# First group of the attention maxima: split into bf16 parts ahead of the turn, moved by one transfer

**Trace summary.** One profiled execution on the slowest core, in us unless ns is written; L12 is line 12 of the kernel. 1 busy time (PEld: TensorE's weight loads), 2 busy tenths in 40 slices (PEclk: granted clock), 3 DMA queues, 4 the chain that ended last, 5 costly groups with the idle time before them and its releaser, 6 DMA issues.

```text
span 338.8 us, 6677 instructions; the slowest of 8 cores (336.2 to 338.8 us)
## 1 busy us (share of the span) xinstructions
PE 323.0 (95%) x2381; PEld 154.8 (46%) x2381; DVE 289.1 (85%) x516; ACT 239.6 (71%) x369; POOL 160.4 (47%) x146
## 2 busy tenths in 40 slices
PE   7878899999999999999999999998999999999996
PEld 2233534432333333333355443453556566667583
DVE  2678899999987989998898979899986789999954
ACT  1443756475867589997997989696998866657651
POOL 3633347600005013654768396956117658847810
PEclk9999999999999999999999999999999999999999
DMA  5477438000016610010330033000640032000001
GB/s 141 90 100 104 57 60 117 21 0 0 5 8 117 72 49 3 1 49 0 88 72 1 4 78 80 0 3 1 153 96 4 3 87 54 2 0 3 33 32 62
DMA packets 16615, 15.66 MB, mean 46 GB/s; under 512 B 6590, under 2 KB 13126, under 8 KB 16582
## 3 DMA queue, kind: packets, MB, share of 16 engines
q1 hardware_dynamic: 15960, 15.14, 22.6%
q10 hardware_dynamic: 622, 0.10, 0.3%
HBM read 1.76 MB, written 1.05 MB: 8 GB/s over the span
## 4 chain that ended last, share of the span: by engine, by line
PE 61%; DVE 25%; issue 4%; DMA 3%; SPq 3%; POOL 3%; ACT 1%; ACTq 0%; DVEq 0%; POOLq 0%
PE o_ps L1193 15%; PE st L1177 12%; DVE mx_half L1462 11%; PE mxs L1154 10%; DVE dw L1491 7%; PE misc L1041 6%; PE misc L1009 3%; POOL dw L930 3%; DMA bq<-in_L_conv_b_proj 2%; PE misc L1154 1%; PE misc L1003 1%; DMA q_stack<-dw 1%; SPq L782 1%; SPq L779 1%; PE mxs L1146 1%
## 5 line engine op out<-in xcount | busy, mean ns | idle before, releaser
L930 POOL TENSOR_TENSOR dw<-dw,dw_product 128x448 f32<-128x448 f32 (+3 forms) x102 | 121.4, 1203 | 95.7 <-ACT dw_product L1332 82.7
L1462 DVE TENSOR_REDUCE mx_half<-mxs 128x1 f32<-128x512 f32 x216 | 140.1, 680 | 20.2 <-PE mxs L1154 12.6
L1278 ACT ACTIVATE probs<-st 128x1024 f32<-128x1024 f32 x86 | 85.7, 1025 | 28.4 <-PE st L1177 27.3
L1154 PE MATMUL mxs<-k_stack,q_stack 96*128 96x512 bf16 x209 | 75.4, 383 | 5.1 <-DVE mx_half L1462 2.2
L1491 DVE SCALAR_TENSOR_TENSOR dw<-padded,w_dw_sb,dw 128x448 f32<-128x448 f32 (+3 forms) x98 | 76.2, 810 | 3.2 <-POOL dw L930 2.8
L1177 PE MATMUL st<-q_stack,k_stack 99*128 99x256 bf16 (+1 forms) x352 | 73.7, 321 | 0.3 <-ACT probs L1278 0.3
L1332 ACT ACTIVATE dw_product<-padded,w_dw_sb 128x448 f32<-128x448 f32 (+3 forms) x102 | 64.5, 662 | 5.1 <-POOL dw L930 4.8
L1154 PEld LDWEIGHTS mxs<-k_stack,q_stack 96*128 96x128 bf16 x209 | 19.4, 97 | 63.0 <-DVE mx_half L1462 44.2
L1193 PE MATMUL o_ps<-probs,v_sb 128*32 128x256 f32 (+1 forms) x480 | 45.8, 479 | 0.0
L1177 PEld LDWEIGHTS st<-q_stack,k_stack 99*128 99x128 bf16 x352 | 33.0, 98 | 25.7 <-issue 6.8
L1278 ACT ACTIVATE l_raw<-st 128x1024 f32<-128x1024 f32 x21 | 21.5, 1024 | 7.0 <-PE st L1177 6.2
(11 more groups left out here) (241 smaller groups left out, 388.6 us busy)
## 6 DMA issues: line engine op xcount, KB each, us to landing
k_stack<-dw SPq DMA_DIRECT2D x24, 128.0 KB, 4.7
q_stack<-dw SPq DMA_DIRECT2D x48, 64.0 KB, 3.3
k_stack<-padded SPq DMA_DIRECT2D x32, 81.0 KB, 2.1
k_stack<-padded SPq DMA_DIRECT2D x16, 126.0 KB, 2.3
k_stack<-padded SPq DMA_DIRECT2D x16, 72.0 KB, 2.1
x_all<-in_x SPq DMA_DIRECT2D x4, 256.0 KB, 5.5
out<-x_all SPq DMA_DIRECT2D x3, 256.0 KB, 2.0
q_stack<-mx_part SPq DMA_DIRECT2D x18, 2.0 KB
```

Source lines behind the costliest of these rows:

```text
L930: pool.tensor_tensor(acc, acc, dw_product[:, adds % PRODUCTS, 0:n], ALU.add).then_inc(pool_adds, 1)
L1154: pe.matmul(banks[COUNT.bank[step]], q_stack[0:STACK, hf, h, queried], k_stack[0:STACK, b, h, half(kh)], start=True, stop=True).then_inc(m ...
L1278: act.activation(probs_of(s, i), st[:, heads, :], ACT.Exp, scale=SCALE).then_inc(probs_ready, 1)
L1462: dve.tensor_reduce(mx_half[:, g % 2, at, kh:kh + 1], banks[COUNT.bank[step]], AX.X, ALU.max).then_inc(mx_taken, 1)
```

**Starting point.**

- time, median of 3: 340.46 us (339.23 to 340.85)
- the profiled execution's own time: 340.55 us
- its span on the slowest core: 338.8 us (all cores 336.2 to 338.8)
- TensorE busy: 323.0 us, 95%
- VectorE busy: 289.1 us, 85%
- ScalarE busy: 239.6 us, 71%
- GpSimd busy: 160.4 us, 47%
- chain that ended last: PE 61%, DVE 25%, issue 4%, DMA 3%, SPq 3%, POOL 3%
- granted TensorE clock: full in all 40 slices

**Task.**

```python
def L0(x, W_proj, b_proj, W_out, b_out):
    xs = x.reshape(b, c, s).transpose(0, 2, 1)           # s = 1024
    qkv = (xs @ W_proj + b_proj).reshape(b, s, 8, 48)
    q, k, v = jnp.split(qkv, 3, axis=-1)
    w = softmax(jnp.einsum('bshd,bthd->bsth', q, k) * 0.25, axis=2)
    res = jnp.einsum('bsth,bthd->bshd', w, v).reshape(b, s, 128)
    return (res @ W_out + b_out + xs)                    # back to b, c, h, w

def L1(x, w_qkv, w_dw, w_pw, w_proj):
    qkv = conv1x1(x, w_qkv)
    agg = conv(conv(qkv, w_dw, 5x5 depthwise), w_pw, groups=48)
    q, k, v = heads(relu, relu, id)(concatenate([qkv, agg]))
    vk = einsum('bhdn,bhen->bhde', pad_ones(v), k)
    out = einsum('bhde,bhen->bhdn', vk, q)
    return x + conv1x1(out[:, :, :-1] / (out[:, :, -1:] + 1e-15), w_proj)
```

**Modification.** For the first group alone, VectorE splits the 128 x 8 columns of maxima (`mx_col`) into three bf16 parts before they are turned. TensorE turns all three parts at once with a bf16 identity, 12 rows of 256, VectorE copies these rows into `first_rows`, and one transfer moves the three rows into `q_stack`. The other groups go as before, and their semaphores count one group less. The bf16 identity is made once on VectorE near the start. `SCHEDULE` is changed with it, in the front and in nearly every slot up to the end; its front and first slots are shown.

```diff
@@ -144,6 +144,11 @@
     return QUAD * width(g) // 128
 
 
+def row_transfers(g):
+
+    return sum(PARTS if x else 1 for x in range(g % 2, g + 1, 2))
+
+
 def turned_rows(g):
 
     return QB if width(g) == HALF else QUAD
...
 
 SCHEDULE = """
 # Front.
-warm*8 load_x.0 warm kf.0.0 qf.0.0 k.0.0 mx*3 k.0.1 mx*3 load_bias kf.0.1 mx*3 fills.0 load_x.1 mx*2 q.0.0 mx*2
-load_stack.0.0.k mx warm mx*2 v.0.0 load_stack.0.0.0 mxT.0.0 v.0.1 q.0.1 warm mx warm mx*2 warm mx*2 mx_rows.0 warm
-mx*2
+load_x.0 warm*5 load_bias warm*2 kf.0.0 qf.0.0 k.0.0 mx*2 warm k.0.1 mx*4 kf.0.1 warm mx*2 load_x.1 mx*3
+load_stack.0.0.k q.0.0 mx*3 fills.0 mx*2 warm*2 v.0.0 mxT.0.0 q.0.1 v.0.1 mx*3 warm mx*2 warm mx load_stack.0.0.0
+mx_rows.0 load_stack.0.1.k mx*2
 # Slot 0.
-scores mx*2 load_stack.0.1.k w_qkv.0.0 mx*2 scores
+scores mx w_qkv.0.0 mx scores mx
 # Slot 1.
-scores mx k.1.0 mx weigh mx load_stack.0.1.0 w_proj.0.0 mx scores mx v.1.0 mx*2
+scores mx k.1.0 mx weigh mx load_stack.0.1.0 w_proj.0.0 mx scores mx
 # Slot 2.
-scores mx mxT.0.1 scores mx
+scores v.1.0 mx*2 scores mxT.0.1 mx
 # Slot 3.
-scores mx load_rest weigh scores mx*2 mx_rows.1 mx pw_full weigh mx k.1.1 mx*3 q.1.0 mx*2
+scores mx weigh load_rest scores mx_rows.1 mx*2 weigh pw_full mx*2 k.1.1 mx*3 q.1.0 mx*2 o_copy.0
...
@@ -567,6 +569,10 @@
         mx_col = sb("mx_col", [128, 2, QB])
         mx_part = sb("mx_part", [QB, 2, PARTS, ROW], BF16)
         mx_rest = sb("mx_rest", [QB, 2, ROW])
+        first_parts = sb("first_parts", [128, PARTS * QB], BF16)
+        first_rest = sb("first_rest", [128, QB])
+        first_rows = sb("first_rows", [PARTS * QUAD, ROW], BF16)
+        unit_b = sb("unit_b", [128, 128], BF16)
         probs = sb("probs", [128, 2, QUAD, HALF])
         o_sb = sb("o_sb", [128, 2, HALF])
         o_rden = sb("o_rden", [128, 2, QB])
@@ -646,6 +652,9 @@
         mx_full, mx_col_ready = sem("mx_full"), sem("mx_col_ready")
         mx_part0_ready, mx_part1_ready, mx_parts_ready = (
             sem("mx_part0_ready"), sem("mx_part1_ready"), sem("mx_parts_ready"))
+        first_part0_ready, first_rest_ready, first_part1_ready, first_parts_ready, unit_b_ready = (
+            sem("first_part0_ready"), sem("first_rest_ready"), sem("first_part1_ready"), sem("first_parts_ready"),
+            sem("unit_b_ready"))
         mx_rows_loaded = [sem(f"mx_rows_loaded{i}") for i in range(2)]
         st_full, pv_done = sem("st_full"), sem("pv_done")
         dve_taps, product_ready, pool_adds = sem("dve_taps"), sem("product_ready"), sem("pool_adds")
@@ -847,7 +856,12 @@
 
                     g = step[1]
                     quad, hf, at = group(g)[1], *queries(g)
-                    sp.wait_ge(mx_parts_ready, g + 1)
+                    if g == 0:
+                        wait_unit_free(sp, "mxT", 0, 0)
+                        sp.dma_start(q_stack[STACK:STACK + PARTS, hf, quad * QUAD:quad * QUAD + QUAD, at],
+                                     first_rows[:, :]).then_inc(mx_rows_loaded[0], 16)
+                        continue
+                    sp.wait_ge(mx_parts_ready, g)
                     for i in range(PARTS):
                         sp.dma_start(q_stack[STACK + i:STACK + i + 1, hf, quad * QUAD:quad * QUAD + QUAD, at],
                                      mx_part[0:turned_rows(g), g % 2, i, 0:turned_columns(g)]).then_inc(
@@ -975,7 +989,15 @@
                 if name == "mxT":
                     g = group_at(b, i)
                     if g == 0:
-                        pe.wait_ge(consts_ready, 1)
+
+                        pe.wait_ge(unit_b_ready, 1)
+                        pe.wait_ge(first_parts_ready, 1)
+                        rows = PARTS * QUAD
+                        for n in range(FIRST // 128):
+                            ins = pe.matmul(to[0:rows, tile(n)], first_parts[:, n * rows:n * rows + rows], unit_b[:, :],
+                                            start=True, stop=True)
+                        return ins
+                    pe.wait_ge(consts_ready, 1)
                     pe.wait_ge(mx_col_ready, g + 1)
                     rows = turned_rows(g)
                     for n in range(turned_columns(g) // 128):
@@ -1160,7 +1182,7 @@
                     b, quad = group(g)[0:2]
                     hf, at = queries(g)
                     if j == 0 and i == 0:
-                        pe.wait_ge(mx_rows_loaded[g % 2], (g // 2 + 1) * PARTS * 16)
+                        pe.wait_ge(mx_rows_loaded[g % 2], 16 * row_transfers(g))
                     if s == 0:
 
                         pe.wait_ge(dve_freed, COUNT.front_freed["dve"])
@@ -1357,14 +1379,17 @@
                     p, n, m = g % 2, turned_rows(g), turned_columns(g)
                     turned = src[0:n, 0:m]
 
-                    need(dve, mx_rows_loaded[p], g // 2 * PARTS * 16)
+                    if g == 0:
+                        dve.tensor_copy(first_rows[:, :], src[0:PARTS * QUAD, 0:FIRST]).then_inc(dve_freed, 1)
+                        return
+                    need(dve, mx_rows_loaded[p], 16 * row_transfers(g - 2))
                     dve.tensor_scalar(mx_part[0:n, p, 0, 0:m], turned, -1.0, None, ALU.mult).then_inc(mx_part0_ready, 1)
-                    dve.wait_ge(mx_part0_ready, g + 1)
+                    dve.wait_ge(mx_part0_ready, g)
                     dve.scalar_tensor_tensor(out=mx_rest[0:n, p, 0:m], in0=turned, scalar=-1.0, in1=mx_part[0:n, p, 0, 0:m],
                                              op0=ALU.mult, op1=ALU.subtract).then_inc(dve_freed, 1)
                     wait_unit_free(dve, *key)
                     dve.tensor_copy(mx_part[0:n, p, 1, 0:m], mx_rest[0:n, p, 0:m]).then_inc(mx_part1_ready, 1)
-                    dve.wait_ge(mx_part1_ready, g + 1)
+                    dve.wait_ge(mx_part1_ready, g)
                     dve.tensor_tensor(mx_part[0:n, p, 2, 0:m], mx_rest[0:n, p, 0:m], mx_part[0:n, p, 1, 0:m],
                                       ALU.subtract).then_inc(mx_parts_ready, 1)
                     return
@@ -1438,6 +1463,8 @@
             sums = v_sb[:, :, :, 0:dims].rearrange("p b k (h d) -> p (b k) h d", d=DH + 1)[:, :, :, DH:DH + 1]
             dve.memset(sums, 1.0)
             dve.memset(v_sb[:, :, :, dims:VW], 1.0).then_inc(values_ready, 1)
+            dve.wait_ge(const_step, IDENT_STEPS)
+            dve.tensor_copy(unit_b[:, :], ident[:, :]).then_inc(unit_b_ready, 1)
             dve.wait_ge(front_loaded, 16 * WEIGHT_DMAS["front"])
             for name in ("kf", "qf"):
                 first = DH * (name == "kf")
@@ -1465,6 +1492,20 @@
                         dve.wait_ge(mx_taken, n + 1)
                         dve.tensor_reduce(mx_col[:, g % 2, 0:blocks(g)], mx_half[:, g % 2, 0:blocks(g), :], AX.X, ALU.max).then_inc(
                             mx_col_ready, 1)
+                    if n + 1 == mx_to(1):
+                        n, by_tile = blocks(0), "p (t h) -> p t h"
+                        column, left = [x.rearrange(by_tile, h=QUAD) for x in (mx_col[:, 0, 0:n], first_rest[:, 0:n])]
+                        part = [first_parts[:, 0:PARTS * n].rearrange("p (t i h) -> p t i h", i=PARTS, h=QUAD)[:, :, i, :]
+                                for i in range(PARTS)]
+                        dve.wait_ge(mx_col_ready, 1)
+                        dve.tensor_scalar(part[0], column, -1.0, None, ALU.mult).then_inc(first_part0_ready, 1)
+                        dve.wait_ge(first_part0_ready, 1)
+                        dve.scalar_tensor_tensor(out=left, in0=column, scalar=-1.0, in1=part[0], op0=ALU.mult,
+                                                 op1=ALU.subtract).then_inc(first_rest_ready, 1)
+                        dve.wait_ge(first_rest_ready, 1)
+                        dve.tensor_copy(part[1], left).then_inc(first_part1_ready, 1)
```

More of the change, by code:

```diff
@@ L190 @@
 # Slot 4.
-scores mx scores mx*3 weigh mx*2 o_copy.0 q.1.1 mx*2
+scores mx scores mx*3 weigh mx*2 q.1.1 mx*2
 # Slot 5.
-scores*2 mx osum.0.0 mx weigh mx*2 v.1.1 load_stack.1.0.k mx o_wide.0 mx*2 den.0.0
+scores mx scores mx osum.0.0 mx weigh mx*2 v.1.1 mx*3 o_wide.0 den.0.0
 # Slot 6.
-scores mx scores mx load_stack.0.1.1 load_stack.0.0.1 beff.0.0 mx
+scores mx scores load_stack.0.1.1 mx beff.0.0 mx
 # Slot 7.
-scores mx scores mx mxT.0.2 weigh mx*2 weigh mx*3 weigh mx*3 o_copy.1
+scores load_stack.0.0.1 mx scores mx mxT.0.2 weigh mx*2 weigh mx*3 weigh mx*3
@@ L198 @@
 # Slot 8.
-scores*2 mx*2
+scores mx o_copy.1 scores mx
 # Slot 9.
-scores mx osum.0.1 mx_rows.2 mx_rows.3 mx scores mx*2 weigh load_conv_w padding mx o_wide.1 mx
+scores mx load_stack.1.0.k osum.0.1 mx_rows.2 mx scores mx_rows.3 mx*2 weigh mx o_wide.1 mx
 # Slot 10.
-scores*2 mx den.0.1 mx weigh mx*2
+scores*2 mx den.0.1 mx weigh mx
 # Slot 11.
-scores*2 mx*2 weigh mx*3
+scores mx*2 scores mx weigh mx*3
 # Slot 12.
-scores*2 mx*2 weigh mx load_stack.1.0.0 mx*2
+scores mx scores padding mx weigh mx load_conv_w mx*2
@@ L208 @@
 # Slot 13.
-scores mx scores weigh load_stack.1.1.k mxT.0.3
```

(122 more changed lines are left out.)

7 lines of the change are left out of this document (2 added, 5 removed).

**Predicted.** The prediction took a serial chain at the front, from first maxima to first scores, to bound the kernel where the change acts. 340.46 - 1.7 = 338.8 us, or 338.7 if the rebuilt order uses the gap; range 336.2 to 341.3.

**Outcome.** The kernel now needs 1.2% more time.

The changed kernel takes 344.06 us (median of 4 runs, 343.68 to 349.68) against 339.85 us for the kernel before, timed on the same chip. The ratio is 1.0118, with a 95% interval of 1.0077 to 1.0159. The profiled execution took 343.74 us, and the span of its slowest core is 342.0 us, where the slowest core of the kernel before had 338.8 us. Ratios and means over cores leave out the runs over 1.5% above the fastest of the same kernel: one of the changed kernel (349.68 us), and of the kernel before 14 of the 34 that were timed beside the experiments.

What follows compares the result with a forecast made beforehand.

Steps and rivals of the forecast that it cites:

- The gain of 1.7 us from the earlier first rows: Front, first group: one transfer issued near 24.4 us instead of 26.28, 1.8 us earlier; 1.7 us of it carried over.
- The parts are ready 0.5 us earlier and the rows are issued 1.8 us earlier: Front, first group: parts in place near 23.8 us instead of 24.27; one transfer, issuing in 0.66 us, out near 24.4.
- The first scores start 1.8 us earlier, since the query stack doesn't stop them: First scores matmul, at 29.16 us before: query stack there by 25.88 us, so rows out 1.8 us earlier let it start earlier.
- The gain is carried to the end: Middle: TensorE busy 99.58 of 100 us, so an earlier start reaches the end; 1.7 of 1.8 us in the likeliest case.
- The turn and its hand-overs stay at 0.5 us: Front, between the split on columns and the copy of rows: the turn with its hand-overs keeps its 0.5 us.
- The other side: Nearly every slot: reordered list holds up maxima or last taps, two or three waits, 342.0 us; slower by over 0.5%: 0.17.

**Why the prediction was wrong.**

The forecast was 338.7 us; 344.06 us was measured, 1.2% above the kernel before. The main cause is the new list of steps, not the new split: with the new split and the old list the kernel took 341.31 us against 340.98 us (ratio 1.0016), with the whole change 344.06 us against 339.85 us (ratio 1.0118). Two terms of the forecast's sum failed. The gain of 1.7 us from the earlier first rows did not reach the time, and the reordered list, which stood at nothing in the sum, cost 3.1 us on the slowest core (342.2 us on average, 339.0 us with the new split in the old list).

Against the kernel before, whose slowest core averages 338.3 us, the changed kernel's is 3.9 us longer. 0.5 us of it is there on cores that keep the full TensorE clock (337.5 against 337.0 us). The other 3.4 us is the distance of the slowest core from these, 4.7 us where it was 1.3 us; in the profiled execution the two slowest cores are the two that lost clock twice, and from the columns to the end they take 321.1 and 321.3 us, the three full-clock cores 316.1 to 317.0 us. Point by point:

- *The parts are ready 0.5 us earlier and the rows are issued 1.8 us earlier.* Right. The four steps on 128 x 8 columns took 0.17 us each, where 0.18 was forecast, and from the columns to the end of the issue it is 2.5 us instead of 4.2, 1.7 us less. The one transfer took 0.82 us to issue, not 0.66, a small term.
- *The first scores start 1.8 us earlier, since the query stack doesn't stop them.* This is the step that failed first. The first rows never set their start. In TensorE's fixed order seven maxima tiles of the next group stand ahead of the first scores, eight in the new order. They begin when the query stack has landed, near 24.2 us, and go at VectorE's pace of 0.6 us a tile. With the split in the old order the first scores came at 27.57 us on a full-clock core, against 27.56 us before. On the full-clock cores it is 7.0 to 7.3 us from the start of the columns to the first scores in the kernel before, and 7.1 to 7.2 us in the changed kernel.
- *The gain is carried to the end.* A part of it arrives by another way. The split in the old order makes full-clock cores 0.7 us shorter (336.3 against 337.0 us). SyncE is free 1.6 us earlier, the next stack starts to load at 23.35 instead of 24.92 us, and VectorE no longer waits 0.79 us for maxima tiles at 36 us. No run isolates this; it is read from the traces of two full-clock cores.
- *The turn and its hand-overs stay at 0.5 us.* Right for the turn, but the forecast counted only the chain. TensorE idles 1.8 to 2.0 us ahead of the turn, where it idled 1.0 us, as it now waits for the four steps too. Between 11 and 32 us one profiled core in eight lost clock in the kernel before, but six with the split in the old order and four in the changed kernel; on one core of each of these two the loss began ahead of the idle stretch. With the split in the old order this gives the 0.7 us back: the slowest core is 2.7 us above the full-clock cores instead of 1.3 us.
- *The other side: the reordered list makes two or three waits of a us each that give the gain back, 342.0 us.* This was the right direction, but it had a chance of 0.17 and no part in the sum, and it was sized too small. The forecast counted the waits themselves. On full-clock cores the order costs 1.2 us (337.5 against 336.3 us), less than the waits it had in mind, but it left out what a wait may do to TensorE's clock. In the changed kernel TensorE idled 1.16 us at 176 us, and three of eight cores then ran at half clock for 7 to 10 us. On the two that had also lost clock in the front the span came to 341.3 and 342.0 us, against 336.9 to 337.9 us on the full-clock cores.

That the new list is the cause is shown by the kernel with the new split and the old list, whose interval (0.9988 to 1.0044) lies below that of the whole change (1.0077 to 1.0159). Where in the list it sits is shown in part. With the new order only behind slot 36 the ratio was 1.0019, with it only up to slot 36 it was 1.0094, without any late loss of clock. So the early part brings most of it, and 1.0094 is not clear of the 1.0118 of both parts together. The four taps that the new list moves to VectorE and the filler that it drops are not the cause by themselves: the kernel at 1.0019 has the four taps, the one at 1.0094 has neither.

The late loss of clock needs both parts of the order and was seen with neither alone. That it comes from the idle stretch of 1.16 us is supported, not proved: the kernels with only one part of the new order, and with none of it, lack both, and moving two score steps into it, which filled a part, left the loss on three cores but shorter (343.39 us, ratio 1.0095). Against it stands that in the kernel before seven of eight cores wait 1.08 to 1.31 us for the query stack, within 4 us of another wait of 0.99 us, and none of them loses its clock. A kernel in which the late stretch is gone with the rest of the new order unchanged was not run.

What decides which core loses its clock stays open. Cores with the same idle stretches kept it or lost it, and some lost it at 15 or 16 us, ahead of both. Eight filler matmuls that closed the early stretch didn't help: the kernel took 350.15 us, four cores were at half clock from 16 us on, ahead of the fillers, and six lost it behind a wait that ended at 43 to 51 us. Nor is it settled what makes full-clock cores slower with the new order up to slot 36. From the columns to the end seven cores of the kernel before take 316.5 to 317.1 us, no less than the three full-clock cores of the changed kernel, so what these three lose lies ahead of the columns. They have them at 20.78 to 20.95 us, the kernel before at 20.4 us on average, but the cores of that kernel differ by 2.2 us among themselves, so one execution each doesn't prove it.

**What to carry to other kernels.**

A transfer or a split that ends a chain in the trace sets the start of the next step only if nothing else stands ahead of that step in its engine's own order: look at what that engine did in the last microseconds before it (here eight maxima tiles paced by another engine), and not at when the data could be there. On a program of eight cores, where the time is that of the slowest, read the clock and the span of every core and keep the span at full clock apart from the slowest core's excess: here the first moved by 0.5 us and the second by 3.4 us. When a change comes with a new order of steps, run it once in the old order, and give the order a term of its own in the sum.

**What the runs showed of the hardware.**

TensorE's granted clock fell from the 2.4 GHz to the 1.2 GHz level behind idle stretches of only 1.2 to 2.0 us, on some cores and not on others with the same program and the same stretch. From 176 to 178 us the engine was busy 0.84 of 2 us on a core whose clock then fell, and 0.84 of 2 us on one whose clock did not. On another core of the changed kernel it fell at 15 us, 7 us behind the last idle stretch over 0.25 us. And it stayed full on seven of eight cores of the kernel before, through two waits of 0.99 and 1.08 to 1.31 us within 4 us. The Trainium skill, Trainium Architecture — The Big Picture, section "What this means for kernel authors", says that the matrix engine runs at 1.2 or 2.4 GHz depending on recent activity; the trace agrees as to the two levels, and these two cores show that equal activity in such a stretch isn't enough to tell the outcome.

Some small VectorE steps were held for as long as a GpSimd addition ran beside them: a subtraction of 16 x 128 took 1.23 us beside it and 0.28 us without it. A product of 128 x 16 took 1.20, 0.95 and 0.67 us beside an addition of 1.13 to 1.14 us, as it began 0.04 us before, 0.22 us after and 0.49 us after the addition's start, and ended 0.03 us behind it each time. Other VectorE steps were not held: the two that read the turned columns of 16 x 128 took 0.27 and 0.28 us beside the same additions. The Trainium skill says on the same page and in the same section that VectorE and GpSimd share a port pair under an exclusive lock; these rows agree with it. A step of a quarter of a microsecond on the path of TensorE is therefore worth keeping away from a long GpSimd addition.
